# The last sub's first layer in products of 128 columns, its closing sums tile by tile

## The chip, the cores and the metric

The kernel runs on one core of a Trainium2 chip. The metric is the device time of one execution in microseconds (us); of the kernel before there are three runs, median 393.89 us (393.78 to 393.99). One more execution was recorded by the profiler, and the rows below are from that one.

The engines by the names of the profile: PE is TensorE (its products), PEld its weight loads, ACT is ScalarE, DVE is VectorE, POOL is GpSimd, SP issues most of the DMAs. Each engine works through its own instructions in order, and they meet at semaphores.

## The reference

One block of a transformer over 2 x 1024 tokens of width 256: a gated cross-attention, then a gated mixture of experts. The part that matters here is the end of the second:

```python
sh = gelu(jnp.einsum('nd,sdh->snh', xf, sw1) + sb1[:, None, :])
shared_out = (jnp.einsum('snh,shd->nd', sh, sw2) + sb2.sum(0)) / S
...
moe_out = jnp.einsum('ne,end->nd', comb, y)
return (shared_out + moe_out).reshape(B, L, D)
...
x = x + jnp.tanh(g_ffn[0]) * _L0_ffn_ref(_layernorm(x, axis=-1), ...)
```

Every token goes through two shared experts (S = 2, hidden width 512 each) and through two of eight routed experts; the sums are added to the residual rows.

## The kernel before, in words

The 2048 tokens are 16 tiles of 128 tokens. The shared experts work on *subs* of two tiles (256 tokens, `SUB`, `TPS = 2`); there are eight, numbered 0 to 7. Subs 0 to 5 are done ahead of the routed experts, with the buffers `early`. The routed experts run as 39 slots. The last two subs come behind the slots, as the tail of the program: sub 6 (`EARLY`) with the buffers `late`, sub 7 (`LAST`) with the buffers `final`.

To keep accuracy, operands of TensorE are split into a high and a low part, both float32r, and each matrix product is three: high by high, low weight by high, high weight by low.

A sub has two layers. The **first layer** (`hidden`, line 1167) makes the hidden values transposed: 8 chunks of 128 hidden units, 2 chunks to a *pair* `j` (4 pairs, `PAIRS`). For each chunk six products (three parts by two halves of the width 256) take a 128 x 128 block of weights as the stationary operand and stream the sub's 256 token columns, into half of PSUM bank 2 + j. Behind a pair's 12 products `sh_psum` is raised. ScalarE then applies the GELU (line 830), two instructions of 256 columns, and copies the high part (line 838, `sh_hi`); VectorE subtracts to get the low part (line 1618, `sh_lo`).

The **second layer** (`project`, line 1199) takes the hidden values as the stationary operand, 128 tokens at a time, and streams the 256 columns of `sw2`, so each of the two tiles of a sub has a sum of its own in a PSUM bank. Two products of a bias (line 1211) go with it. In all a sub has 50 products there: 32 with the high part, 16 with the low, 2 of the bias. The last products of a tile raise `acc_psum`, and VectorE adds the tile to its residual rows (line 1878, `add_last`), whose store of 128 KB SP then issues (line 476).

The order of the tail on TensorE is written out by hand: the first layer of sub 6, the first layer of sub 7, the second layer of sub 6, the second layer of sub 7. Beside it VectorE adds the routed experts' results, read back in four groups of four tiles, to the residual rows (lines 1868 and 1871, `add_got`); a finished group's store of 512 KB is issued by SP (line 480). VectorE's order at the end is: one group, the sums of sub 6, two groups, the sums of sub 7.

Of the kernel before, what the change touches and what calls it, by code (L numbers as in the profile page):

```python
# [24 lines left out]
P = 128  # L25
# [4 lines left out]
KD = D // P  # L30
# [5 lines left out]
HC = HID // P  # L36
# [4 lines left out]
SUB = 256  # L41
TPS = SUB // P
NSUB = TOK // SUB
EARLY = 6
PAIRS = SHC // 2
# [17 lines left out]
def build(nc, x, ctx, g_xattn, g_ffn, g_x, b_x, g_c, b_c, Wq, Wk, Wv, Wo,  # L63
          router_w, router_b, w1, b1, w2, b2, sw1, sb1, sw2, sb2, out):
    st = ExitStack()
    with st:
# [3 lines left out]
        def sem(name):  # L70
            return st.enter_context(nc.semaphore(name))

        psum = st.enter_context(nc.psum_tensor("psum", [P, 8 * BANK], F32))
        bank = [psum[:, i * BANK:(i + 1) * BANK] for i in range(8)]
# [50 lines left out]
        sw1_s = [v[:, 0:SW_WORDS].rearrange("p (s k n) -> p s k n", s=S, k=KD) for v in sw_s]  # L125
        sw2_s = [v[:, SW_WORDS:].rearrange("p (m n) -> p m n", m=SHC) for v in sw_s]
# [60 lines left out]
        def shared_buffers(name, cols_at, stage_at):  # L187
            return (split(name + "_cols", [P, TPS, KD, P], cols_at, cols_at + KD * SUB),
                    at_words(name + "_stage", [P, 2, 2, SUB], stage_at),
                    split(name + "_hT", [P, SHC, SUB], stage_at + 4 * SUB, stage_at + 4 * SUB + HT_WORDS))  # L190
# [4 lines left out]
        final = shared_buffers("final", AT_W + W_WORDS + SUB_WORDS, AT_W2)  # L195
# [80 lines left out]
        cols_hi, cols_ready, comb_ready, ct_psum, bias_hi, cur_ready, sh_psum, sh_raw, sh_hi, sh_lo, acc_psum, acc_free = (  # L276
            sem(n) for n in ("cols_hi", "cols_ready", "comb_ready", "ct_psum", "bias_hi", "cur_ready", "sh_psum", "sh_raw",
                             "sh_hi", "sh_lo", "acc_psum", "acc_free"))
# [24 lines left out]
        def peeled(t):  # L303
            return isinstance(t, int)
# [52 lines left out]
        def turn_of(c):  # L357

            return c - len(LATER)
# [32 lines left out]
        LAST = NSUB - 1  # L392
        assert LAST == EARLY + 1
        ACC, LAST_ACC = 6, 2
# [284 lines left out]
        def _(act):  # L679
# [146 lines left out]
            def activations(j, buffers):  # L826

                _, stage, _ = buffers
                for u in range(2):
                    last = nc.scalar.activation(stage[:, j % 2, u, :], bank[2 + j][:, u * SUB:(u + 1) * SUB], ACT.Gelu,  # L830
                                                bias=sb1_col[:, 2 * j + u:2 * j + u + 1])
                last.then_inc(sh_raw, 1)

            def activations_kept(c, j, buffers):

                _, stage, (hT_h, _) = buffers
                act.wait_ge(sh_raw, c * PAIRS + (j + 1))
                nc.scalar.activation(hT_h[:, 2 * j:2 * j + 2, :], stage[:, j % 2, :, :], ACT.Copy).then_inc(sh_hi, 1)
# [108 lines left out]
        def _(pe):  # L947
# [34 lines left out]
            for n in range(4):  # L982
                if n % (4 // NQ) == 0:
                    pe.wait_ge(ld_q[n // (4 // NQ)], 16)
                for u in range(4):
                    c, k = n * 2 + u // 2, u % 2
                    last = nc.tensor.transpose(bank[WQ_BANK + n][:, u * P:(u + 1) * P], wq_sb[:, k, c * P:(c + 1) * P],
                                               ident[:, :])
# [166 lines left out]
            def hidden(c, buffers, pairs=range(PAIRS), parts=None):  # L1155

                (cols_h, cols_l), _, _ = buffers
                pe.wait_ge(cols_ready, c + 1)
                for j, us in parts or [(j, range(2)) for j in pairs]:
                    if (not peeled(c) or c >= 1) and 0 in us:  # L1160
                        pe.wait_ge(sh_raw, (c - 1) * PAIRS + (j + 1))
                    for u in us:
                        s, hc = (2 * j + u) // HC, (2 * j + u) % HC
                        n = 0
                        for w_part, x_part in ((sw1_s[0], cols_h), (sw1_s[1], cols_h), (sw1_s[0], cols_l)):
                            for k in range(KD):
                                last = nc.tensor.matmul(bank[2 + j][:, u * SUB:(u + 1) * SUB],  # L1167
                                                        w_part[:, s, k, hc * P:(hc + 1) * P], x_part[:, :, k, :],
                                                        start=(n == 0), stop=(n == 3 * KD - 1))
                                n += 1  # L1170
                    if 1 in us:
                        last.then_inc(sh_psum, 1)

            def bias_columns(c, steps=1):

                pe.wait_ge(comb_ready, turn_of(c) + 1)
                for n in range(steps):
                    for t in range(TPS):
                        last = nc.tensor.transpose(bank[0][0:COPIES * GAP, n * SUB + t * P:n * SUB + (t + 1) * P],
                                                   comb_cur[:, n, t, :], ident[:, :])  # L1180
                last.then_inc(ct_psum, 1)

            def later_biases(c):

                pe.wait_ge(cur_ready, turn_of(c) + 1)
                for t in range(TPS):
                    last = nc.tensor.matmul(bank[1][:, t * D:(t + 1) * D], bias_w[:, 1, t * P:(t + 1) * P],
                                            bias_rows[:, :], start=True, stop=True)
                last.then_inc(bias_psum, 1)

            def projection(buffers, acc):

                _, _, (hT_h, hT_l) = buffers

                def products(j, h_part, w_parts, start=False, stop=False, tiles=range(TPS)):
                    for t in tiles:
                        for m in (2 * j, 2 * j + 1):
                            for w_part in w_parts:
                                last = nc.tensor.matmul(bank[acc + t][:, 0:D], h_part[:, m, t * P:(t + 1) * P],  # L1199
                                                        w_part[:, m, :],  # L1200
                                                        start=start and m == 2 * j and w_part is w_parts[0],
                                                        stop=stop and m == 2 * j + 1)
                        if stop:
                            last.then_inc(acc_psum, 1)
                    return last

                def add_bias(turn, slot):

                    pe.wait_ge(cur_ready, turn_of(turn) + 1)
                    for t in range(TPS):  # L1210
                        nc.tensor.matmul(bank[acc + t][:, 0:D], bias_w[:, slot, t * P:(t + 1) * P], bias_rows[:, :],
                                         start=False, stop=False)

                return products, hT_h, hT_l, add_bias

            def project(c, buffers, with_bias=True, with_later=False, acc=ACC, bias=None):

                products, hT_h, hT_l, add_bias = projection(buffers, acc)
                turn, slot = bias or (c, 0)
                if acc == ACC:  # L1220
                    pe.wait_ge(acc_free, c * TPS + TPS)
                for j in range(PAIRS):
                    pe.wait_ge(sh_hi, c * PAIRS + (j + 1))
                    products(j, hT_h, sw2_s, start=(j == 0))
                    if j == 1 and with_bias:
                        add_bias(turn, slot)
                        if with_later:
                            later_biases(c)
                    if j >= 1:
                        pe.wait_ge(sh_lo, c * PAIRS + j)  # L1230
                        products(j - 1, hT_l, sw2_s[0:1])
                pe.wait_ge(sh_lo, c * PAIRS + PAIRS)
                products(PAIRS - 1, hT_l, sw2_s[0:1], stop=True)

            def fold_all():

# [31 lines left out]
            products, hT_h, hT_l, _ = projection(early, ACC)  # L1268
# [52 lines left out]
            products, hT_h, hT_l, add_bias = projection(early, ACC)  # L1321
# [72 lines left out]
            give(SLOT_TILES - 1, (SLOT_TILES - 1) % 2, SLOT_TILES - 1)  # L1394
            hidden(EARLY, late, range(1, PAIRS))
            bias_columns(EARLY, 2)
            hidden(LAST, final)
            pe.wait_ge(ye_ready, SLOT_TILES)
            project(EARLY, late)
            pe.wait_ge(sh_raw, LAST * PAIRS + TPS)  # L1400
            project(LAST, final, acc=LAST_ACC, bias=(EARLY, 1))

        @block.vector
        def _(dve):
# [208 lines left out]
            def hidden_rest(c, j, buffers):  # L1613

                _, stage, (hT_h, hT_l) = buffers
                dve.wait_ge(sh_hi, c * PAIRS + (j + 1))
                pair = slice(2 * j, 2 * j + 2)
                nc.vector.tensor_tensor(hT_l[:, pair, :], stage[:, j % 2, :, :], hT_h[:, pair, :].bitcast(F32),
                                        ALU.subtract).then_inc(sh_lo, 1)
# [294 lines left out]
```

## Time and profile before

| what | value |
|---|---|
| median of 3 runs | 393.89 us (393.78 to 393.99) |
| profiled execution, its own time | 393.77 us |
| span of that execution, first to last instruction | 392.0 us |
| TensorE busy | 383.4 us, 98% of the span |
| VectorE, ScalarE, GpSimd busy | 72%, 64%, 56% |
| mean granted clock of TensorE | 1.000 |

The span is the time from the first to the last instruction of the profiled execution; 1.77 us of its own time lie around it. A busy TensorE is one that has products in its pipe: a product is recorded for longer than the distance to the next one, so what a product costs in a stream is read as the distance from start to start.

### The profile page before, as it was taken

The numbers are of one execution on the slowest core, as the hardware profiler recorded it, in microseconds if no ns is written. First come the engines' busy times: TensorE is split into PE (matmuls) and PEld (weight loads), VectorE is DVE, ScalarE is ACT, GpSimd is POOL, SyncE is SP. The second block draws the span as 40 slices with busy tenths as digits, with TensorE's granted clock in tenths as the row PEclk, the third lists the DMA queues.
The fourth block names the chain that finished last, engine by engine and source line by source line (L and its number), as shares of the span: only waits on it lengthen the run. The fifth ranks groups of instructions, "written<-read, shape, count | busy, mean of one in ns | idle before, by whom it ended". The sixth has DMA issues, their size and how long they took to land.

```text
span 392.0 us, 9111 instructions
## 1 busy us (share of the span) xinstructions
PE 383.4 (98%) x2750; PEld 357.1 (91%) x2751; DVE 280.8 (72%) x611; ACT 249.6 (64%) x601; POOL 217.8 (56%) x260
## 2 busy tenths in 40 slices
PE   8999989999999999999999999999999999999996
PEld 7998979899899899899999989999999999999996
DVE  4798799888888997796799785555445554445396
ACT  2776545655665635896668757666776667767750
POOL 7366567688788762577780225555555555552200
PEclk9999999999999999999999999999999999999999
DMA  7990000000000066004920112222222222231397
GB/s 242 305 299 2 2 13 28 16 13 28 13 13 27 17 225 245 14 4 82 270 84 2 28 41 71 75 75 82 81 67 81 69 79 81 72 72 44 95 355 237
DMA packets 32090, 35.76 MB, mean 91 GB/s; under 512 B 9394, under 2 KB 26108, under 8 KB 32060
## 3 DMA queue, kind: packets, MB, share of 16 engines
q1 hardware_dynamic: 27212, 25.08, 21.4%
q0 software_dynamic: 4768, 10.28, 8.7%
q8 instruction: 16, 0.26, 0.4%
q14 instruction: 14, 0.11, 0.1%
q10 hardware_dynamic: 80, 0.02, 0.0%
HBM read 25.79 MB, written 9.59 MB: 90 GB/s over the span
## 4 chain that ended last, share of the span: by engine, by line
PE 82%; DVE 6%; DMA 4%; ACT 3%; POOL 2%; issue 2%; DVEq 0%; POOLq 0%; ACTq 0%
PE psum L1314 14%; PE psum L1363 14%; PE psum L1199 9%; PE psum L1085 9%; PE psum L1129 8%; PE psum L1167 8%; PE psum L1382 4%; DMA y_rows<-ybuf 4%; PE psum L1052 3%; PE psum L1303 2%; PE psum L971 2%; PE psum L1009 2%; PE psum L1033 2%; POOL half_sum L574 1%; PE psum L952 1%
## 5 line engine op out<-in xcount | busy, mean ns | idle before, releaser
L1841 DVE COPY hs<-psum 128x512 f32<-128x512 f32 x39 | 27.0, 691 | 57.1 <-PE psum L1363 57.1
L654 POOL DMA_INDIRECT xsl<-y_rows,table x39 | 37.7, 966 | 53.7 <-PE psum L1303 38.1
L661 POOL DMA_INDIRECT y_tok<-ysl,table x39 | 38.4, 984 | 32.2 <-ACT ysl L913 32.2
L930 ACT ACTIVATE hr<-psum,b_cur 128x128 f32<-128x128 f32 x156 | 44.4, 372 | 2.3 <-DVE hr_lo L1831 1.2
L913 ACT ACTIVATE ysl<-psum,table 128x256 f32<-128x256 f32 x39 | 18.5, 475 | 38.9 <-PE psum L1314 38.9
L638 POOL DMA_INDIRECT names<-named,pos x32 | 35.0, 1094 | 12.3 <-issue 8.8
L591 POOL TENSOR_TENSOR Eb<-Eb,rinv 128x512 f32<-128x512 f32 x32 | 33.6, 1070 | 9.8 <-DVE rinv L1566 9.8
L795 ACT ACTIVATE yTb<-psum 128x256 f32<-128x256 f32 x16 | 6.2, 385 | 43.5 <-PE psum L1148 43.5
L574 POOL TENSOR_TENSOR half_sum<-Eb 128x512 f32<-128x512 f32 x16 | 20.6, 1290 | 18.1 <-ACT Eb L766 18.0
L1314 PE MATMUL psum<-w_hi,hr_hi 128*128 x156 | 28.0, 301 | 0.0
L1363 PE MATMUL psum<-w_hi,xsT_hi 128*128 x78 | 27.6, 436 | 0.3 <-DVE xsT_lo L1825 0.3
L1831 DVE TENSOR_TENSOR hr_lo<-hr,hr_hi 128x512 fp32r<-128x512 f32 x39 | 26.6, 681 | 1.8 <-ACT hr_hi L934 1.8
L830 ACT ACTIVATE early_stage<-psum,vec_col 128x256 f32<-128x256 f32 x48 | 19.9, 465 | 11.5 <-PE psum L1167 10.6
L934 ACT ACTIVATE hr_hi<-hr 128x512 fp32r<-128x512 f32 x39 | 24.6, 632 | 1.2
L1314 PE MATMUL psum<-w_hi,hr_lo 128*128 x156 | 25.1, 283 | 0.0
L1314 PE MATMUL psum<-w_lo,hr_hi 128*128 x156 | 24.9, 281 | 0.0
L1363 PE MATMUL psum<-w_hi,xsT_lo 128*128 x78 | 24.7, 397 | 0.0
L759 ACT ACTIVATE pt_hi<-psum 128x512 fp32r<-128x512 f32 x32 | 17.7, 598 | 10.7 <-PE psum L1052 10.7
L1199 PE MATMUL psum<-sw_hi,early_hT_hi 128*128 128x256 f32 x96 | 24.3, 288 | 0.1
L1363 PE MATMUL psum<-w_lo,xsT_hi 128*128 x78 | 24.4, 393 | 0.0
L1199 PE MATMUL psum<-sw_lo,early_hT_hi 128*128 128x256 f32 x96 | 23.8, 282 | 0.0
L1382 PE MATMUL psum<-ident,hs 128*128 128x128 f32 x156 | 23.4, 273 | 0.0
(246 smaller groups left out, 1176.6 us busy)
## 6 DMA issues: line engine op xcount, KB each, us to landing
w_raw<-in_L_ffn_w SPq DMA_DIRECT2D x2, 4096.0 KB, 18.4
y_got<-y_tok SPq DMA_DIRECT2D x8, 512.0 KB, 7.4
xs_all<-in_x SPq DMA_DIRECT2D x4, 512.0 KB, 12.5
sw_raw<-in_L_ffn_sw SPq DMA_DIRECT2D x2, 1024.0 KB, 13.7
y_rows<-ybuf SPq DMA_DIRECT2D x16, 128.0 KB, 1.7
out<-xs_all SPq DMA_DIRECT2D x3, 512.0 KB, 3.0
wq_sb<-in_L_xattn_Wq SPq DMA_DIRECT2D x2, 512.0 KB, 6.8
wo_sb<-in_L_xattn_Wo SPq DMA_DIRECT2D x1, 1024.0 KB, 15.4
```

The source lines that it names most:

```text
L591: nc.gpsimd.tensor_tensor(Eb[q][:, heads, :], Eb[q][:, heads, :], rinv[:, q, heads].unsqueeze(2).broadcast_to([P, H // 2, CTX]), ALU.mult) ...
L638: nc.gpsimd.indirect_dma_start(names, bass.IndirectOffsetOnAxis(ap=pos[:, k, t:t + 1], axis=0), named[:, k, t, :], None).then_inc(scattere ...
L654: nc.gpsimd.indirect_dma_start(xsl[:, s % 2, :], None, y_rows, bass.IndirectOffsetOnAxis(ap=table[:, s, 0:1].bitcast(I32), axis=0)).then_i ...
L661: nc.gpsimd.indirect_dma_start(y_tok, bass.IndirectOffsetOnAxis(ap=table[:, s, 1:2].bitcast(I32), axis=0), ysl[:, s % 2, :], None).then_in ...
L930: last = nc.scalar.activation(hr[:, m, :], bank[4 + par][:, m * P:(m + 1) * P], ACT.Gelu, bias=b1_cur[:, par, m:m + 1])
L1085: last = nc.tensor.matmul(bank[2 + 2 * par + g][:, :], x_part[:, par, k, :], a_part[:, at(b), k, g * BANK:(g + 1) * BANK].rearrange("p b n ...
L1129: last = nc.tensor.matmul(bank[1][:, 0:D], p_part[:, c, :], v_part[:, at(b), c, :].rearrange("p b n -> p (b n)"), start=start and n == 0, ...
L1167: last = nc.tensor.matmul(bank[2 + j][:, u * SUB:(u + 1) * SUB], w_part[:, s, k, hc * P:(hc + 1) * P], x_part[:, :, k, :], start=(n == 0), ...
L1199: last = nc.tensor.matmul(bank[acc + t][:, 0:D], h_part[:, m, t * P:(t + 1) * P], w_part[:, m, :], start=start and m == 2 * j and w_part i ...
L1314: last = nc.tensor.matmul(bank[6 + par][:, 0:D], h_part[:, par, m, :], w_part[:, at(e), m, :].rearrange("p e n -> p (e n)"), start=(n == 0 ...
L1363: last = nc.tensor.matmul(bank[2 + par][:, :], x_part[:, k, :], w_part[:, at(e), k, :].rearrange("p e n -> p (e n)"), start=(n == 0), stop ...
L1382: last = nc.tensor.transpose(bank[4 + par][:, m * P:(m + 1) * P], hs[:, m * P:(m + 1) * P], ident[:, :])
```

## The change

The first layer of the last sub is made by a new function, `hidden_by_tiles`: each product streams 128 columns (one tile) instead of 256, the six products of a chunk are done for tile 0 and then for tile 1, and `sh_psum` is raised once a pair, behind both tiles. Its second layer is called with `by_tiles`: up to the third pair it is as before; then it waits for the high and the low part of the fourth pair together, and makes the last products of tile 0 (fourth pair high, third pair low, fourth pair low), raises `acc_psum`, and does the same for tile 1. The other engines' instructions are the same, in the same order.

```diff
+            def hidden_by_tiles(c, buffers):
+
+                (cols_h, cols_l), _, _ = buffers
+                pe.wait_ge(cols_ready, c + 1)
+                for j in range(PAIRS):
+                    pe.wait_ge(sh_raw, (c - 1) * PAIRS + (j + 1))
+                    for u in range(2):
+                        s, hc = (2 * j + u) // HC, (2 * j + u) % HC
+                        for t in range(TPS):
+                            n = 0
+                            for w_part, x_part in ((sw1_s[0], cols_h), (sw1_s[1], cols_h), (sw1_s[0], cols_l)):
+                                for k in range(KD):
+                                    last = nc.tensor.matmul(bank[2 + j][:, u * SUB + t * P:u * SUB + (t + 1) * P],
+                                                            w_part[:, s, k, hc * P:(hc + 1) * P], x_part[:, t, k, :],
+                                                            start=(n == 0), stop=(n == 3 * KD - 1))
+                                    n += 1
+                    last.then_inc(sh_psum, 1)
...
-            def project(c, buffers, with_bias=True, with_later=False, acc=ACC, bias=None):
+            def project(c, buffers, with_bias=True, with_later=False, acc=ACC, bias=None, by_tiles=False):
...
-                for j in range(PAIRS):
+                ahead = PAIRS - 1 if by_tiles else PAIRS
+                for j in range(ahead):
...
-                pe.wait_ge(sh_lo, c * PAIRS + PAIRS)
-                products(PAIRS - 1, hT_l, sw2_s[0:1], stop=True)
+                if by_tiles:
+                    pe.wait_ge(sh_hi, c * PAIRS + PAIRS)
+                    pe.wait_ge(sh_lo, c * PAIRS + PAIRS)
+                    for t in range(TPS):
+                        products(PAIRS - 1, hT_h, sw2_s, tiles=range(t, t + 1))
+                        products(PAIRS - 2, hT_l, sw2_s[0:1], tiles=range(t, t + 1))
+                        products(PAIRS - 1, hT_l, sw2_s[0:1], stop=True, tiles=range(t, t + 1))
+                else:
+                    pe.wait_ge(sh_lo, c * PAIRS + PAIRS)
+                    products(PAIRS - 1, hT_l, sw2_s[0:1], stop=True)
...
-            hidden(LAST, final)
+            hidden_by_tiles(LAST, final)
...
-            project(LAST, final, acc=LAST_ACC, bias=(EARLY, 1))
+            project(LAST, final, acc=LAST_ACC, bias=(EARLY, 1), by_tiles=True)
```

On TensorE, the first chunk of the last sub's first layer, behind the transposes of the bias weights (`comb_cur`). `final_cols` are the token columns, `sw` the shared weights; 128x256 is the size of a product's result. Before:

```order
L1179 MATMUL psum<-ident,comb_cur 96x128 x4
L1167 MATMUL psum<-final_cols_hi,sw_hi 128x256 x2
L1167 MATMUL psum<-final_cols_hi,sw_lo 128x256 x2
L1167 MATMUL psum<-final_cols_lo,sw_hi 128x256 x2
L1167 MATMUL psum<-final_cols_hi,sw_hi 128x256 x2
```

and now:

```order
L1197 MATMUL psum<-ident,comb_cur 96x128 x4
L1186 MATMUL psum<-final_cols_hi,sw_hi 128x128 x2
L1186 MATMUL psum<-final_cols_hi,sw_lo 128x128 x2
L1186 MATMUL psum<-final_cols_lo,sw_hi 128x128 x2
L1186 MATMUL psum<-final_cols_hi,sw_hi 128x128 x2
L1186 MATMUL psum<-final_cols_hi,sw_lo 128x128 x2
L1186 MATMUL psum<-final_cols_lo,sw_hi 128x128 x2
L1186 MATMUL psum<-final_cols_hi,sw_hi 128x128 x2
```

The six products of a chunk stand twice, each half as wide; the eighth row opens the second chunk, as the fifth did before.

On TensorE, the end of the program: the last products of the second layer of the last sub, from the third pair's low part (before: the second pair's) on. `final_hT` are the hidden values. Before:

```order
L1199 MATMUL psum<-sw_hi,final_hT_lo 128x256 x4
L1199 MATMUL psum<-sw_hi,final_hT_hi 128x256
L1199 MATMUL psum<-sw_lo,final_hT_hi 128x256
L1199 MATMUL psum<-sw_hi,final_hT_hi 128x256
L1199 MATMUL psum<-sw_lo,final_hT_hi 128x256
L1199 MATMUL psum<-sw_hi,final_hT_hi 128x256
L1199 MATMUL psum<-sw_lo,final_hT_hi 128x256
L1199 MATMUL psum<-sw_hi,final_hT_hi 128x256
L1199 MATMUL psum<-sw_lo,final_hT_hi 128x256
L1199 MATMUL psum<-sw_hi,final_hT_lo 128x256 x8
```

and now:

```order
L1217 MATMUL psum<-sw_hi,final_hT_lo 128x256 x4
L1217 MATMUL psum<-sw_hi,final_hT_hi 128x256
L1217 MATMUL psum<-sw_lo,final_hT_hi 128x256
L1217 MATMUL psum<-sw_hi,final_hT_hi 128x256
L1217 MATMUL psum<-sw_lo,final_hT_hi 128x256
L1217 MATMUL psum<-sw_hi,final_hT_lo 128x256 x4
L1217 MATMUL psum<-sw_hi,final_hT_hi 128x256
L1217 MATMUL psum<-sw_lo,final_hT_hi 128x256
L1217 MATMUL psum<-sw_hi,final_hT_hi 128x256
L1217 MATMUL psum<-sw_lo,final_hT_hi 128x256
L1217 MATMUL psum<-sw_hi,final_hT_lo 128x256 x4
```

Before, the eight low products stand together at the end, and both tiles close within the last four. Now tile 0 has four high and four low products and closes, and then tile 1 has the same.

## Rows read from the trace of the kernel before

**Rows 1.** The page: busy time by engine, and the granted clock in 40 slices.

```profile
PE 383.4 (98%) x2750; PEld 357.1 (91%) x2751; DVE 280.8 (72%) x611; ACT 249.6 (64%) x601; POOL 217.8 (56%) x260
...
PEclk9999999999999999999999999999999999999999
```

**Rows 2.** The chain that ended last, from 360 us: start, length, work.

```profile
370.71 5.75 PE psum L1167 x48
...
384.62 3.61 PE psum L1199 x30
...
388.25 0.48 DVE xs_all L1878
```

**Rows 3.** The waits from 362 us: who waited for whom, us, times, longest.

```profile
DVE late_hT_lo L1618 <- ACT late_hT_hi L838: 5.0, 4, 2.9
...
DVE xs_all L1878 <- PE psum L1199: 0.7, 2, 0.4
```

**Rows 4.** Busy time by stretch: length, us busy (instructions) by engine, clock, DMA.

```profile
370.44:376.18 5.74, 5.74 (x51) 5.74 (x50) 4.38 (x7) 5.48 (x13) 0.00 (x0) 1.00 1.02 319
376.18:382.20 6.02, 6.02 (x53) 6.02 (x52) 5.59 (x6) 1.79 (x4) 0.00 (x0) 1.00 1.10 351
...
388.45:392.00 3.55, 0.00 (x0) 0.00 (x0) 0.68 (x2) 0.00 (x0) 0.00 (x0) 1.00 0.66 222
```

**Rows 5.** The timeline, VectorE: start, length, engine, line, work; in brackets idle before.

```profile
378.16 1.28 DVE L1618 TENSOR_TENSOR final_hT_lo<-final_stage,final_hT_hi 128x512 fp32r<-128x512 f32 x2
...
382.26 0.88 DVE L1878 SCALAR_TENSOR_TENSOR xs_all<-psum,half_tg,xs_all 128x256 f32<-128x256 f32 x2 [0.42 <-PE psum L1199]
...
386.70 1.22 DVE L1871 TENSOR_TENSOR xs_all<-xs_all,y_got 128x1024 f32<-128x1024 f32 x1
388.25 0.88 DVE L1878 SCALAR_TENSOR_TENSOR xs_all<-psum,half_tg,xs_all 128x256 f32<-128x256 f32 x2 [0.33 <-PE psum L1199]
```

**Rows 6.** The timeline, products of 512 columns.

```profile
25.02 0.62 PE L1085 MATMUL psum<-A_hi,xn_lo 128*128 128x512 f32 x2
...
26.39 0.62 PE L1085 MATMUL psum<-A_hi,xn_lo 128*128 128x512 f32 x2
```

**Rows 7.** The timeline of weight loads around 165.5 us.

```profile
165.52 0.31 PEld L1246 LDWEIGHTS psum<-chosen,before 128*128 128x128 f32 x2
165.75 0.30 PEld L1247 LDWEIGHTS psum<-chosen,ones 128*128 128x128 f32 x2
165.97 0.19 PEld L1167 LDWEIGHTS psum<-early_cols_hi,sw_hi 128*128 128x128 f32 x1
```

**Rows 8.** The timeline of weight loads around 160 us.

```profile
160.08 0.52 PEld L1117 LDWEIGHTS psum<-rw_sb,yTb 128*128 128x128 f32 x4
160.52 0.19 PEld L1199 LDWEIGHTS psum<-sw_hi,early_hT_hi 128*128 128x128 f32 x1
```

**Rows 9.** The timeline, float32 products of 128 columns.

```profile
7.41 3.79 PE L971 MATMUL psum<-cnT,wk_sb 96*128 96x128 f32 x32
```

**Rows 10.** Groups of products, the same line: busy us, mean ns of one, idle before.

```profile
L971 PE MATMUL psum<-cnT,wk_sb 96*128 96x128 f32 x32 | 3.8, 277 | 0.0
```

**Rows 11.** Groups of weight loads: busy us, mean ns of one, idle before.

```profile
L1117 PEld LDWEIGHTS psum<-rw_sb,yTb 128*128 128x128 f32 x64 | 9.3, 190 | 0.9
...
L1167 PEld LDWEIGHTS psum<-final_cols_hi,sw_hi 128*128 128x128 f32 x16 | 2.5, 191 | 0.0
```

**Rows 12.** The timeline of ScalarE at its end.

```profile
376.50 0.84 ACT L830 ACTIVATE final_stage<-psum,vec_col 128x256 f32<-128x256 f32 x2
377.37 0.63 ACT L838 ACTIVATE final_hT_hi<-final_stage 128x512 fp32r<-128x512 f32 x1
```

**Rows 13.** The timeline of SP's DMA issues at the end.

```profile
387.95 0.38 SPq L480 DMA_DIRECT2D out<-xs_all  x1
388.76 1.11 SPq L476 DMA_DIRECT2D out<-xs_all  x2
```

**Rows 14.** Busy time in the stretch of the last stores, columns as in rows 4.

```profile
389.00:391.20 2.20, 0.00 (x0) 0.00 (x0) 0.13 (x1) 0.00 (x0) 0.00 (x0) 1.00 1.01 340
```

## The prediction, made before the changed kernel ran

> **What bounds the kernel now.** I read the page first. TensorE is busy for 98% of the span, and its granted clock, 9 in each of the 40 slices, is the full 2.4 GHz to the end [rows 1]. Next the chain that ended last, from 360 us on: it stays on TensorE, through 48 first-layer products of the last sub (L1167, 5.75 us), then the second layers of both late subs (L1199), and leaves it at 388.25 us for VectorE's closing adds [rows 2]. So I asked the waits of the tail whether TensorE waits for anybody: it stands in no row as the one that waits, while VectorE waits for it before the closing adds (L1878) [rows 3]. The stretches confirm it: TensorE is busy for 5.74 of 5.74 us and for 6.02 of 6.02 us, at clock 1.00 [rows 4]. A microsecond put into these products is therefore a microsecond for all that follows on TensorE. VectorE sits idle for 0.42 us before it adds sub 6's sums [rows 5], so TensorE is already the later of the two there, and a later TensorE is felt in full.
>
> **Step 1: the first layer by tiles.** 48 products of 256 columns become 96 of 128. The columns streamed are the same; weight loads double from 48 to 96, since neighbouring products in the loop never share weights. Before, the row has 5.75/48 = 0.120 us from start to start [rows 2]. The question is the pitch of a float32r product of 128 columns, and this trace has none, so I bound it.
>
> From below, by columns: the 512-column products start 25.02 to 26.39 us apart for six, 0.228 each [rows 6]. From 0.228 at 512 and 0.120 at 256 a straight line gives 0.011 us plus 0.424 ns a column, at 128 columns 0.0655 us. 96 x 0.0655 = 6.29 us, 0.54 more than now. It can't fall below nothing on this line, as the columns are the same and the fixed part is paid twice as often.
>
> By weight loads: there are products whose columns are too few to matter. L1246 and L1247 (float32, 64 columns, each run as two instructions) have loads that begin at 165.52, 165.75 and 165.97 us, 0.45 us for four, 0.1125 each [rows 7]. The 8-column products of the router (L1117) take 0.44 us for four loads, 0.110 each [rows 8], although next to nothing streams. Their streaming differs eightfold and the pitch by 2%, so it is the load of 128 weight columns that sets it. Are float32r weights loaded as float32's are? The load records say so: 191 ns for the sub's own float32r weights, 190 for the router's [rows 11]. Loads overlap the product ahead (a load begins every 0.120 us while 256 columns stream), so at 128 columns the load, not the stream, comes last. I take 0.1125, the nearer of the two in columns: 96 x 0.1125 = 10.80, less 5.75 = +5.05 us. With 0.110 it is +4.81; with no change of pitch at all, 0.120, it is 96 x 0.120 - 5.75 = +5.77.
>
> From above: if a short float32r product were run like a full float32 one, its price is L971's, 128 columns, two instructions at (3.79 - 0.277)/31 = 0.113 us each [rows 9, 10], 0.227 for one. 96 x 0.227 - 5.75 = +16.0 us. I use it as an end, not as the value: at 256 and 512 columns float32r runs one instruction a product, and nothing in the rows makes a shorter one another kind of work.
>
> The rows thus show a floor of 0.11 us for any product that brings 128 new weight columns. The Trainium skill, TensorE: Matmul & The Clock Gate, section LDWEIGHTS, has the load time as weight columns over 1.2, which for 128 is 107 ns; by that alone the step would cost 96 x 0.107 - 5.75 = +4.5 us, and the floor of 110 to 112 ns agrees with it. The Trainium skill, the same page, section Back-to-back issue gap, speaks the other way: it gives a stream of load and product pairs about 81 ns at 128 columns, which would make the step +2.0 us. That section's 131 ns at 512 columns is not what this trace has (228), so I hold to the rows.
>
> **Step 2: does anyone else become late, or hide it?** The change signals each pair of hidden chunks when both its tiles are done, as before, and ScalarE still takes 256 columns per instruction: nothing behind it starts earlier for the narrower products. With +5.05 the first layer ends at 376.18 + 5.05 = 381.2 us. ScalarE's last pair, 0.84 and 0.63 us [rows 12], and VectorE's rest, about 0.65, then end near 383.5. They are wanted when the last sub's second layer begins, at 382.20 + 5.05 = 387.3. So the new joint wait (high and low part of the fourth pair together) is met with room. VectorE's in-order queue holds one group's adds behind that rest, 2 x 1.22 us, done by about 386; sub 6's sums come at 387.3. Everything from there hangs on TensorE: the two closing adds, the two remaining groups (four adds of 1.22 us, the last from 386.70 [rows 5]), their stores. All move by the same amount. The stores of the kernel's end cannot take it up, being issued only behind those adds.
>
> **Step 3: the last products tile by tile.** The same 50 products at 0.120 us. Tile 0's sum closes 8 products before the end instead of 2, 0.72 us earlier. VectorE is in the last group's add until 386.70 + 1.22 = 387.92, so tile 0's add goes from 388.25 to about 387.95 at the best, and tile 1's, which now starts near 388.73, to 388.49, right behind its last product: 0.24 us earlier in the frame of before. But these adds only release stores of 128 KB each. The last group's 512 KB store is issued at 387.95, the two small ones from 388.76 [rows 13], and the DMA engines are full (share 1.01, 340 GB/s) from 389.0 to 391.2 us [rows 14]: 768 KB at that rate take 2.3 us. An earlier small store joins the same full queue. What is late next is the 512 KB store, which the change doesn't touch. I cost step 3 at 0; its bounds are 0 and -0.24 us.
>
> **Sum.** The profiled execution took 393.77 us, 0.12 under the median of 393.89, within the spread of the runs. 393.77 + 5.05 + 0 = 398.82, I say 398.8 us. Its own range: from 0.108 a product (2% under the lowest floor) with the full 0.24 off, to 0.124 (3% over today's pitch), which is 398.1 to 399.9.
>
> **The rivals.** A difference under 0.2%, 0.79 us, is what a measurement of this kernel can't tell from none.
>
> *Columns set the pitch (not slower).* Float32r weights load beside the stream without showing, and the float32 floors of [rows 7, 8] come from float32's two passes, not from the load. Then +0.54, less up to 0.24: 394.1 to 394.3 us, no change. It decides below a pitch of (5.75 + 0.79)/96 = 0.068 us. For it: the column line holds at 256 and 512. Against it: equal load records, and a float32 instruction of 8 columns with nothing to stream that still takes 0.110. The Trainium skill, TensorE: Matmul & The Clock Gate, section Back-to-back issue gap, has 134 cycles, 56 ns, for an isolated product of 128 columns; by that it would be 393.4. Chance 0.07; a real gain, past 0.2%, would need step 3 to give far more than its bound: 0.02.
>
> *Part of the load hides.* If float32r weights take a part of float32's time, the pitch lies between 0.0655 and 0.1125; in the middle, 0.089, it is +2.8 us, 396.6. For it: the floor is measured on another type. Against: 191 and 190 ns. Chance 0.05.
>
> *A short float32r product costs what float32 costs.* +16.0, 409.8 us. For it: no row shows float32r under 256 columns. Against: the one instruction a product at both sizes seen. Chance 0.08.
>
> *The time is hidden.* The longer first layer would have to fill a wait of TensorE. There is none in the tail [rows 3, 4], so I give it no chance apart from the first.
>
> **How the numbers follow.** The forecast has 0.78, the rivals 0.07, 0.02, 0.05 and 0.08. Slower by over 0.2% are the forecast, the partly hidden load and the float32 price: 0.91. Within 0.2%: 0.07. Faster: 0.02. The forecast's own range holds some 0.75; to reach 0.8 I go down to the partly hidden load, 395.6, and a little above 0.124 a product, to 400.1.
>
> **What would show it.** Right: the 96 products of the new line span about 10.8 us instead of 5.75, load starts 0.11 us apart, clock 1.00; TensorE still without a wait to its end, at about 393.5; VectorE waiting about 1.3 us (387.3 less 386) for sub 6's sums in place of 0.42; tile 0's last add close behind the last group's, but the same 3.55 us from TensorE's end to the end of the span [rows 4]. Wrong: load starts 0.07 apart (columns), 0.22 or two records a product (float32's price), a TensorE wait ahead of the last second layer, or a clock that falls below 1.00.

## The result, and the profile after

The changed kernel takes 398.78 us (median of 7 runs, 397.74 to 399.59) against 393.74 us for the kernel before on the same chips (8 runs, 392.25 to 394.16). The ratio is 1.0133, 95% interval 1.0116 to 1.0150: slower by about 5.2 us (4.6 to 5.9). 398.8 us was forecast. The profiled execution took 399.0 us, 5.23 more than that of before.

The page of the changed kernel, busy time by engine and the granted clock in 40 slices; [rows 1] answer to it:

```profile
PE 388.6 (98%) x2798; PEld 362.4 (91%) x2799; DVE 281.0 (71%) x611; ACT 249.8 (63%) x601; POOL 217.8 (55%) x260
...
PEclk9999999999999999999999999999999999999999
```

TensorE has 48 products more and 5.2 us more of busy time; VectorE, ScalarE and GpSimd have the same to within 0.2 us. The chain that ended last in the changed kernel (start, length, work), which answers to [rows 2]:

```profile
370.98 10.67 PE psum L1186 x96
381.65 1.95 PE psum L1217 x16
...
383.85 5.76 PE psum L1217 x48
...
389.85 3.85 PE psum L1217 x32
...
393.71 0.48 DVE xs_all L1905
```

The first layer of sub 7 (now L1186) is 10.67 us for 96 products, 0.1111 each, where it was 5.75 us for 48: +4.92. The chain reaches it 0.27 us later than before (370.98 against 370.71), which is before anything that changed and lies within the spread of the executions (it begins between 370.06 and 371.06 us in the runs below), and from TensorE's end to the end of the span are 3.62 us instead of 3.55. 4.92 + 0.27 + 0.07 is the 5.3 us between the spans (397.3 and 392.0).

The changed kernel's stretches (length, busy us and instructions of PE, PEld, DVE, ACT, POOL, clock, DMA share, GB/s), as in [rows 4]:

```profile
370.74:381.49 10.75, 10.75 (x99) 10.75 (x97) 6.94 (x9) 5.95 (x13) 0.00 (x0) 1.00 1.03 328
381.49:387.52 6.03, 6.03 (x52) 6.03 (x52) 3.15 (x5) 1.47 (x3) 0.00 (x0) 1.00 0.39 125
387.52:393.68 6.16, 6.16 (x52) 5.95 (x50) 5.95 (x7) 0.00 (x0) 0.00 (x0) 1.00 0.61 201
393.68:397.30 3.62, 0.00 (x0) 0.00 (x0) 0.48 (x1) 0.00 (x0) 0.00 (x0) 0.88 0.66 220
```

Only the first of them has grown by more than 0.1 us, at clock 1.00; the second layer of sub 6 has its 6.03 us as before (6.02). The waits of the changed kernel's tail (who waited for whom, us, times, longest), as in [rows 3]:

```profile
ACT final_stage L830 <- PE psum L1186: 4.9, 4, 1.3
...
DVE xs_all L1905 <- PE psum L1217: 1.3, 2, 1.2
```

TensorE again stands in no row as the one that waits. ScalarE now waits 1.2 to 1.3 us for each pair of the first layer, which costs nothing, and VectorE 1.17 us for sub 6's sums, where it had waited 0.42. The timeline of VectorE, sub 6's sums and the last add of sub 7 (start, length, engine, line, work; in brackets the idle time before):

```profile
387.49 0.88 DVE L1905 SCALAR_TENSOR_TENSOR xs_all<-psum,half_tg,xs_all 128x256 f32<-128x256 f32 x2 [1.17 <-PE psum L1217]
...
393.71 0.48 DVE L1905 SCALAR_TENSOR_TENSOR xs_all<-psum,half_tg,xs_all 128x256 f32<-128x256 f32 x1 [0.17 <-PE psum L1217]
```

How does the longer first layer reach the end? Not only by TensorE's last product. From sub 6's sums on VectorE works all but without a pause until the last group is added (382.26 to 387.92 us before, 387.49 to 393.14 now), SP issues that group's 512 KB store 0.03 us later, and the span ends 4.05 us behind this issue before and 4.13 behind it now. Sub 6's sums come behind sub 7's first layer on TensorE, so this path is delayed as well.

### The profile page after: what moved, and what is told of

It is laid out like the page before. It is cut to its first block, busy times and chain, and to the rows that moved or that the text cites. A ratio compares the mean times of both kernels' runs of the same rounds, so it can differ in the third digit from the quotient of the medians.

```text
span 397.3 us, 9208 instructions
## 1 busy us (share of the span) xinstructions
PE 388.6 (98%) x2798; PEld 362.4 (91%) x2799; DVE 281.0 (71%) x611; ACT 249.8 (63%) x601; POOL 217.8 (55%) x260
## 4 chain that ended last, share of the span: by engine, by line
PE 82%; DVE 6%; DMA 5%; POOL 3%; ACT 2%; issue 2%; DVEq 0%; POOLq 0%; ACTq 0%
PE psum L1341 14%; PE psum L1390 14%; PE psum L1217 10%; PE psum L1085 8%; PE psum L1129 7%; PE psum L1167 7%; PE psum L1409 4%; DMA y_rows<-ybuf 3%; PE psum L1186 3%; PE psum L1052 3%; PE psum L1330 2%; PE psum L971 2%; PE psum L1009 2%; PE psum L1033 2%; POOL half_sum L574 2%
## 5 line engine op out<-in xcount | busy, mean ns | idle before, releaser
L759 ACT ACTIVATE pt_hi<-psum 128x512 fp32r<-128x512 f32 x32 | 17.7, 597 | 10.7 <-PE psum L1052 10.7
```

## The experiments

Times are medians; a ratio is to runs of the kernel before on the same chip, with its 95% interval.

### The two halves of the change by themselves

*The first layer alone.* Edit to the changed kernel:

```diff
-            project(LAST, final, acc=LAST_ACC, bias=(EARLY, 1), by_tiles=True)
+            project(LAST, final, acc=LAST_ACC, bias=(EARLY, 1))
```

> Only the first layer of sub 7 by tiles (96 products of 128 columns); its second layer as in the kernel before. Theory (the whole loss is the first layer, 0.1116 us a product as in the changed kernel's trace): 96 x 0.1116 - 5.75 = +4.96 us over the kernel before, near 398.7, the same as the changed kernel within noise. Rival (the tile by tile sums give back 0.2 us or cost something of their own): this kernel and the changed one differ by 0.2 us or more, which the ends of the two traces would show, from the last product to the end of the span.

Measured: 398.78 us, ratio 1.0122 (1.0098 to 1.0145). The chain has the same 96 products in the same time:

```profile
370.55 10.67 PE psum L1186 x96
...
393.05 0.48 DVE xs_all L1905
```

It is the changed kernel's time; its span ends at 396.8 us, 3.56 behind its last product, against 3.62 in the changed kernel. The whole loss is the first layer.

*The closing sums alone.* Edit to the changed kernel:

```diff
-            hidden_by_tiles(LAST, final)
+            hidden(LAST, final)
```

> Only the closing sums of sub 7 tile by tile; its first layer as in the kernel before. Theory (the end is the drain of the last three stores, and the 512 KB one is issued as before): no change, 393.5 to 393.9; in the trace tile 1's add ends about 0.2 us earlier against TensorE's end, and the span still ends 4.05 to 4.15 us behind the issue of the last 512 KB store. Rival (the adds are on the path): -0.24 us, and the end follows tile 1's add.

Measured: 393.80 us, ratio 0.9999 (0.9988 to 1.0010). The timeline of VectorE at the end of this kernel (start, length, engine, line, work):

```profile
387.86 0.48 DVE L1905 SCALAR_TENSOR_TENSOR xs_all<-psum,half_tg,xs_all 128x256 f32<-128x256 f32 x1
388.51 0.48 DVE L1905 SCALAR_TENSOR_TENSOR xs_all<-psum,half_tg,xs_all 128x256 f32<-128x256 f32 x1 [0.17 <-PE psum L1217]
```

The timeline of SP's issues there:

```profile
385.57 2.78 SPq L480 DMA_DIRECT2D out<-xs_all  x2
388.39 1.50 SPq L476 DMA_DIRECT2D out<-xs_all  x2
```

The stretch of its last stores (columns as in rows 4):

```profile
389.00:391.20 2.20, 0.00 (x0) 0.00 (x0) 0.00 (x0) 0.00 (x0) 0.00 (x0) 1.00 1.03 341
```

The second of the two closing adds in the kernel before, which the rows ahead show only together with the first:

```profile
388.65 0.48 DVE L1878 SCALAR_TENSOR_TENSOR xs_all<-psum,half_tg,xs_all 128x256 f32<-128x256 f32 x1
```

Against this and [rows 13 and 14]: tile 1's add starts 0.04 us behind TensorE's end (388.47) where before it started 0.20 behind it (388.65 against 388.45), and the first small store is issued at 388.39 instead of 388.76. The queue is as full as before until 391.2 us, and the span ends at 392.1, 4.13 us behind the issue of the last 512 KB store (387.97). The adds came earlier and the end did not.

### The dose

*Two of the four pairs by tiles.* Edit to the changed kernel (`hidden_by_tiles` takes the pairs as an argument):

```diff
-            hidden_by_tiles(LAST, final)
+            hidden_by_tiles(LAST, final, range(0, 2))
+            hidden(LAST, final, range(2, PAIRS))
```

> The changed kernel with half the dose: pairs 0 and 1 of sub 7's first layer by tiles (48 products of 128 columns), pairs 2 and 3 as before (24 of 256). Theory (TensorE never waits in the tail, each product pays its pitch): 48 x 0.1116 - 24 x 0.120 = +2.48 us, near 396.2. Rival (a wait or a queue elsewhere was lengthened, not the products): not half of the loss; all of it or none.

Measured: 395.49 us, ratio 1.0049 (1.0033 to 1.0065), 1.3 to 2.6 us. The chain has both kinds side by side:

```profile
370.24 5.31 PE psum L1186 x48
375.55 2.91 PE psum L1167 x24
```

The forecast of 2.48 lies in the upper part of that interval. In the trace 5.31 + 2.91 - 5.75 = 2.47 us: half the products, half the loss, 0.111 us for one of 128 columns and 0.121 for one of 256.

### What sets the pitch: load or stream

0.111 us at 128 columns is also about what a stream at half rate would give (at twice the 0.42 ns a column between the products of 256 and of 512 columns, 128 columns take 0.11). The next runs tell the two apart. They change only the shapes of sub 7's first layer.

*64 and 96 weight columns, 128 moving.* The edit for 64; the other run has 96 in its place:

```diff
-                                    last = nc.tensor.matmul(bank[2 + j][:, u * SUB + t * P:u * SUB + (t + 1) * P],
-                                                            w_part[:, s, k, hc * P:(hc + 1) * P], x_part[:, t, k, :],
+                                    last = nc.tensor.matmul(bank[2 + j][0:64, u * SUB + t * P:u * SUB + (t + 1) * P],
+                                                            w_part[:, s, k, hc * P:hc * P + 64], x_part[:, t, k, :],
```

> The changed kernel with 64 weight columns instead of 128 in the first layer of sub 7: it leaves out half of each chunk's hidden units, the moving 128 columns stay. Theory (the load of the weight columns sets the pitch): the load halves, the pitch falls to what the stream of 128 columns needs, 0.065 to 0.07 us, 96 products in 6.3 to 6.7 us. Rival (a float32r product under 256 columns streams at half rate, 128 columns in 107 ns): the pitch stays at 0.111, 10.7 us.

> As the run with 64 weight columns, with 96 of them: it leaves out a quarter of each chunk's hidden units. Theory (load): the pitch goes with the weight columns, 96 x 0.107/128 + 0.0045 = 0.085 us, 8.1 us for 96 products. Rival (half-rate stream): 0.111, 10.7 us.

Measured, one run each: 393.27 and 396.38 us. The chain with 64 weight columns:

```profile
370.06 5.76 PE psum L1186 x96
```

The chain with 96:

```profile
370.90 8.13 PE psum L1186 x96
```

0.0600 and 0.0847 us a product, with the same 128 columns streaming. From 64 to 128 weight columns the pitch goes from 0.0600 to 0.1111, 0.80 ns a weight column. The half-rate stream is out: 128 columns pass in 0.060 us or less, less than the 0.065 to 0.07 expected for them. With 64 weight columns 96 products cost what 48 of 256 columns did, and the kernel is as fast as before.

*64 weight columns at 256 moving*, an edit of the kernel before (`m` is 64 in this sub alone):

```diff
-                                last = nc.tensor.matmul(bank[2 + j][:, u * SUB:(u + 1) * SUB],
-                                                        w_part[:, s, k, hc * P:(hc + 1) * P], x_part[:, :, k, :],
+                                last = nc.tensor.matmul(bank[2 + j][0:m, u * SUB:(u + 1) * SUB],
+                                                        w_part[:, s, k, hc * P:hc * P + m], x_part[:, :, k, :],
```

> The kernel before (256 columns a product) with 64 weight columns in sub 7's first layer: it leaves out half of each chunk's hidden units. Theory (at 256 columns the stream, not the load, comes last): the 48 products keep their 0.120 us, 5.75 us, and the time of the kernel before. Rival (the load also sets part of the pitch at 256): under 0.115, 5.5 us or less.

Measured: 393.39 us, one run. The chain:

```profile
370.61 5.46 PE psum L1168 x48
```

0.1138 us a product: these are the rival's numbers (under 0.115, 5.5 us or less). The stream is the larger part at 256 columns, as halving the load takes only 5% off, but the load of 128 weight columns adds 0.006 us to each.

*The same weights twice.* The first product of a chunk streams 256 columns, the other five are two of 128 with the same weights (`weights` is the 128 x 128 block) one behind the other:

```diff
+                                if n == 0:
+                                    nc.tensor.matmul(bank[2 + j][:, u * SUB:(u + 1) * SUB], weights, x_part[:, :, k, :],
+                                                     start=True, stop=False)
+                                else:
+                                    for t in range(TPS):
+                                        last = nc.tensor.matmul(bank[2 + j][:, u * SUB + t * P:u * SUB + (t + 1) * P],
+                                                                weights, x_part[:, t, k, :],
+                                                                start=False, stop=(n == 3 * KD - 1 and t == TPS - 1))
```

> Sub 7's first layer in 88 products: of the six of a chunk the first streams 256 columns, the other five are each two products of 128 columns one behind the other with the same weights. Theory (every product loads its weights, whatever stood in the array): 88 loads in the trace, 8 x 0.120 + 80 x 0.1116 = 9.9 us. Rival (weights that already stand in the array are not loaded again): about 48 loads, and the second of each two at 0.065 us, 8 x (0.120 + 5 x 0.177) = 8.0 us.

Measured: 397.14 us, one run. The groups of its weight loads (busy us, mean ns, idle before):

```profile
L1191 PEld LDWEIGHTS psum<-final_cols_lo,sw_hi 128*128 128x128 f32 x32 | 4.2, 192 | 0.0
L1191 PEld LDWEIGHTS psum<-final_cols_hi,sw_lo 128*128 128x128 f32 x32 | 4.2, 192 | 0.0
L1191 PEld LDWEIGHTS psum<-final_cols_hi,sw_hi 128*128 128x128 f32 x16 | 2.5, 190 | 0.0
L1187 PEld LDWEIGHTS psum<-final_cols_hi,sw_hi 128*128 128x128 f32 x8 | 1.5, 192 | 0.0
```

Two of the chain's eight chunks:

```profile
370.10 1.07 PE psum L1191 x10
371.16 0.17 PE psum L1187
371.33 1.07 PE psum L1191 x10
372.40 0.17 PE psum L1187
```

88 loads for 88 products, and 1.24 us a chunk, 9.9 in all as expected: each product, as it is written here, brings a load of its own, also when its weights already stand in the array. Ordering two products by their weights buys nothing here.

*64 moving columns*, 192 products:

```diff
-                        for t in range(TPS):
+                        for t in range(2 * TPS):
...
-                                    last = nc.tensor.matmul(bank[2 + j][:, u * SUB + t * P:u * SUB + (t + 1) * P],
-                                                            w_part[:, s, k, hc * P:(hc + 1) * P], x_part[:, t, k, :],
+                                    last = nc.tensor.matmul(bank[2 + j][:, u * SUB + t * 64:u * SUB + (t + 1) * 64],
+                                                            w_part[:, s, k, hc * P:(hc + 1) * P],
+                                                            x_part[:, t // 2, k, t % 2 * 64:(t % 2 + 1) * 64],
```

> The changed kernel with sub 7's first layer in 192 products of 64 columns, all 128 weight columns. Theory (load): the pitch stays at 0.1116 however few columns stream, 192 x 0.1116 = 21.4 us, a span 10.7 us over the changed kernel's. Rival (half-rate stream): 0.058, the 192 products take 11.1 us, as the changed kernel's 96 do.

Measured: 425.94 us, one run; the 192 products take 35.72 us. Both expectations missed the time, and the stretches (columns as in rows 4) say why:

```profile
371.06:375.70 4.64, 4.64 (x45) 4.64 (x43) 2.63 (x4) 1.29 (x3) 0.00 (x0) 1.00 1.02 330
377.51:405.68 28.17, 28.17 (x134) 28.17 (x134) 4.44 (x5) 3.31 (x7) 0.00 (x0) 0.50 0.23 72
406.78:410.36 3.58, 3.58 (x18) 3.58 (x18) 1.97 (x3) 1.47 (x3) 0.00 (x0) 0.50 0.00 0
410.78:416.54 5.76, 5.76 (x51) 5.76 (x50) 2.74 (x5) 0.00 (x0) 0.00 (x0) 1.00 0.38 128
```

The granted clock fell from 1.00 to 0.50, from 2.4 to 1.2 GHz, some 5 us after the products of 64 columns began, and came back about 4 us after those of 256 columns had taken their place. Its weight loads in order of time, ahead of the fall and behind it:

```profile
375.26 0.30 PEld L1186 LDWEIGHTS psum<-final_cols_lo,sw_hi 128*128 128x128 f32 x2
375.48 0.30 PEld L1186 LDWEIGHTS psum<-final_cols_hi,sw_hi 128*128 128x128 f32 x2
...
378.37 0.55 PEld L1186 LDWEIGHTS psum<-final_cols_hi,sw_hi 128*128 128x128 f32 x2
378.80 0.55 PEld L1186 LDWEIGHTS psum<-final_cols_hi,sw_lo 128*128 128x128 f32 x2
```

At full clock the pitch is 0.111 us with 64 columns as with 128, so the floor is the load's, as expected; at half the clock it is 0.213. It is not the size of the result either: 64 weight columns and 64 moving columns both halve it, and only the first shortened the pitch.

### The end of the kernel

*The groups first.* VectorE adds the two remaining groups ahead of sub 6's sums, and SP stores them first, on the kernel before:

```diff
             add_got(1)
-            add_last(EARLY, ACC)
             add_got(2)
             add_got(3)
+            add_last(EARLY, ACC)
             add_last(LAST, LAST_ACC)
...
-                if n == 0:
-                    store_late(EARLY)
+            store_late(EARLY)
             store_late(LAST)
```

> The kernel before with VectorE's and SP's order at the end changed: the two remaining groups are added and stored ahead of sub 6's sums, and sub 6's stores go behind the groups' stores. Products as in the kernel before. Theory (the drain of the last 768 KB sets the end): the last 512 KB store is issued 1.2 us earlier, near 386.7, the last two small stores find a shorter queue and land about 1.7 us after issue as the 128 KB stores of the attention stage do, not 2.5: -0.4 to -0.8 us, near 393.1. Rival (the end is TensorE's end plus two adds and a store's own latency): no change.

> As the run with the groups first, and in addition the closing sums of sub 7 tile by tile. Theory (with the drain out of the way the adds are on the path): another -0.2 us against the run with the groups first, -0.6 to -1.0 against the kernel before, near 392.9. Rival (the drain or a store's latency still sets the end): the same as the run with the groups first.

Measured: 393.87 us, ratio 1.0011 (1.0002 to 1.0021), and with the closing sums by tiles 394.25 us, 1.0019 (1.0006 to 1.0031): neither is faster, and by these intervals both are slower by 0.02 to 0.31%, at the edge of what a measurement of this kernel can tell. The timeline of VectorE in the first of the two:

```profile
384.71 1.22 DVE L1867 TENSOR_TENSOR y_got<-y_got,y_got 128x1024 f32<-128x1024 f32 x1 [0.28 <-DMA y_got<-y_tok]
385.97 1.22 DVE L1870 TENSOR_TENSOR xs_all<-xs_all,y_got 128x1024 f32<-128x1024 f32 x1
387.23 1.66 DVE L1877 SCALAR_TENSOR_TENSOR xs_all<-psum,half_tg,xs_all 128x256 f32<-128x256 f32 x4
```

Its stretches behind the last add (columns as in rows 4):

```profile
389.00:390.00 1.00, 0.00 (x0) 0.00 (x0) 0.00 (x0) 0.00 (x0) 0.00 (x0) 1.00 1.03 344
390.00:391.00 1.00, 0.00 (x0) 0.00 (x0) 0.00 (x0) 0.00 (x0) 0.00 (x0) 1.00 1.01 339
391.00:391.50 0.50, 0.00 (x0) 0.00 (x0) 0.00 (x0) 0.00 (x0) 0.00 (x0) 0.92 0.42 143
```

I had left out two things. The last group's results are not read back before 384.7 us, so its adds can't start earlier than that (they had started at 385.44; the chain that ended last in this kernel goes back to that reading, and not to TensorE), and sub 6's two stores now stand in the last queue too: 1 MB to drain instead of 768 KB. The last 512 KB store is issued at 387.22 us, 0.73 earlier, and 256 KB more take 0.77 us at 340 GB/s, so nothing is won. VectorE's last add ends at 388.89 us and the DMA engines work until 391.2, as before. It speaks for the drain as the end, though not as I had forecast.

*The last group in halves.* Its adds, and its store, in two pieces of two tiles, on the kernel before (`parts` gives the two halves for the last group, and the whole for any other):

```diff
+                for i, part in enumerate(parts(n)):
+                    nc.vector.tensor_tensor(y_got[0][:, part, :], y_got[0][:, part, :], y_got[1][:, part, :],
+                                            ALU.add).then_inc(pair_summed, 1)
+                    dve.wait_ge(pair_summed, n + i + 1)
+                    nc.vector.tensor_tensor(xs_all[:, part, :], xs_all[:, part, :], y_got[0][:, part, :],
+                                            ALU.add).then_inc(summed, 1)
...
+                for i, part in enumerate(parts(n + 1)):
+                    sp.wait_ge(summed, n + i + 2)
+                    sp.dma_start(out_rows[:, part, :], xs_all[:, part, :]).then_inc(out_stored, 16)
```

> The kernel before, with the last group's adds and its store of 512 KB in two halves of two tiles (256 KB each); everything else as before, sub 6's sums and stores ahead of them as before. Theory (the drain behind the last stores sets the end): the first half's store is issued 1.2 us earlier, so 512 KB instead of 768 KB are to be moved from 389.0 on; 0.4 to 0.6 us less, near 393.1. Rival (the end is the last small store's own latency behind its add): no change.

> As the run in halves, and the closing sums of sub 7 tile by tile. Theory (with a shorter drain the adds come on the path): up to another 0.2 us less than the run in halves, near 392.9. Rival: the same as the run in halves, since the queue still holds 256 KB when the small stores are issued.

Measured: 393.15 us, ratio 0.9988 (0.9978 to 0.9998), and with the closing sums by tiles 392.99 us, 0.9984 (0.9972 to 0.9997). The timeline of the last products in the kernel with the halves alone:

```profile
386.81 1.12 PE L1207 MATMUL psum<-sw_hi,final_hT_lo 128*128 128x256 f32 x8
```

Its stretches of the last stores:

```profile
389.00:390.00 1.00, 0.00 (x0) 0.00 (x0) 0.00 (x0) 0.00 (x0) 0.00 (x0) 1.00 1.04 344
390.00:390.50 0.50, 0.00 (x0) 0.00 (x0) 0.00 (x0) 0.00 (x0) 0.00 (x0) 1.00 0.27 88
```

From TensorE's end (387.93 us) to the end of the span (391.0) are 3.07 us instead of 3.55: 0.48 less, with the same products, the same closing adds, and the first small store issued as far behind TensorE's end as before (0.32 us, 0.31 before); the queue is empty by 390.2 us, 2.2 us behind TensorE's end, where before it was full until 391.2, 2.75 behind it. An estimate from these numbers comes out the same: 256 KB less behind the last issue are 0.77 us at 340 GB/s, and VectorE's adds in halves take 0.27 us more (the last group's end at 387.67, 0.26 us ahead of TensorE's end, where it had been 0.53), which leaves 0.50. In the second kernel the same stretch is 3.06 us, so the sums by tiles add nothing there either; the two ratios overlap. These two are the only kernels here that do the whole work in less time than both the kernel before and the changed one, by 0.1 to 0.2% against the former, which is about what a measurement of this kernel can tell.

## Why the prediction was right or wrong, point by point

**TensorE bounds the tail, and its time is felt in full: right.** TensorE waits in neither tail, the half dose costs half, and the stretches behind the first layer keep their length. This is shown for sub 7's first layer. The same is not shown for what TensorE does behind sub 6's sums: the end hangs on the last 512 KB store, which follows VectorE's adds, and no run made sub 7's second layer shorter or longer.

**The pitch of a short product: right in kind, 1% off in size.** 0.1125 us was taken from float32 loads [rows 7], 0.1111 was measured, so 4.92 us instead of 5.05. That the forecast met the median to 0.02 us is luck: the measured loss is known to 4.6 to 5.9 us. That the weights set it was inferred from products of another type; the runs with 64 and 96 weight columns show it for this one. The Trainium skill, TensorE: Matmul & The Clock Gate, section LDWEIGHTS, gives columns over 1.2: 107, 80 and 53 ns for 128, 96 and 64. The trace bears out the slope, with pitches of 111, 85 and 60 ns, 4 to 7 ns above those, at the granted clock of 1.00. The Trainium skill, the same page, section Back-to-back issue gap, gives about 81 ns at 128 columns for a stream of load and product pairs; these products take 111 ns.

**The bound from below by columns: wrong.** The line through 256 and 512 columns gave 0.0655 us at 128; the stream needs 0.060 or less. That this line "holds at 256 and 512" was no support, as it was drawn through these two points. The point at 256 held a share of the load, as the 64-column weights show (0.1138 against 0.120). The rival that rested on it, "columns set the pitch", would thus have cost nothing rather than 0.54 us. It didn't come to decide.

**What waits downstream: right.** VectorE was forecast to wait about 1.3 us for sub 6's sums, it waits 1.17; TensorE's end was forecast at 393.5 us, it is 393.68. The new joint wait for the fourth pair is met: TensorE is busy for 6.16 of the 6.16 us of sub 7's second layer.

**The closing sums cost and bring nothing: right, with one reading off.** Tile 1's add moved by 0.16 us against TensorE's end (0.17 in the changed kernel), not by the 0.24 forecast: the prediction let it start at 388.73, when the first add ends, but the two adds overlap and it had started at 388.65. The end did not follow. That the queue of the last stores sets it was an argument then; the halves show it, since they shorten the end with no closing add of sub 7 made earlier against TensorE's end.

**The float32 price, the hidden load: fallen.** One load record a product, and no pitch between: 0.1111 throughout.

## What to carry to other kernels

A float32r product with 128 weight columns costs at least its weight load, 0.111 us here, so narrowing its moving side from 256 to 128 columns almost doubles the cost of a first layer (5.75 to 10.67 us), and here nothing came back. Whether ScalarE starting on each half would give some of it back was not tried. Such a floor can be found in a trace by looking for products that stream next to nothing. And an end that hangs on a full store queue is shortened by fewer bytes behind the last issue, not by earlier adds.

## What had not been expected of the hardware

TensorE's clock fell to 1.2 GHz in a stretch that the profile calls 100% busy, with products of 64 columns behind loads of 128, and stayed there for some 34 us, in the one run that has them; with products of 128 columns at the same pitch it stayed at 2.4 GHz for all of 10.7 us. The weight load slows with it, 0.213 us a product instead of 0.111. What in those products lets the clock fall was not taken apart, nor was the run repeated.
